# Two graph-convolution layers: sorted edges as four interleaved streams, one carry a group, streams joined at a layer's end

## The chip, the cores and the metric

The kernel runs on one core of a Trainium2 chip. The metric is the device time of one execution in microseconds; a small number of runs is summed up by their median. Times of single instructions come from one profiled execution.

## The reference

N = E = 50000 nodes and edges, D = 128 features, R = 8 edge types, L = 2 layers. `dst` is sorted ascending and denser at small values, `src` and the types are random.

```python
h = relu(layernorm(x))
for l in range(2):
    m = relu(h[src] + edge_attr)                       # one message per edge
    seg = etype * n + dst
    mean = segment_sum(m, seg) / maximum(count(seg), 1)
    h = einsum('rnd,rdo->no', mean.reshape(R, n, D), w[l]) + h @ root[l] + b[l]
    h = batch_norm(h, gamma[l], beta[l])
    if l == 0: h = relu(h)
out = x + h
```

## The kernel before

The kernel never forms the mean per type and node. For each edge it multiplies the message by the matrix of the edge's type, weights it with 1 / count, and sums over the edges of one node; the node rows then go to a table `acc[l]` in HBM.

**Tiles and groups.** A tile holds 127 edges in partitions 1 to 127. Partition 0 is kept for the open sum: edges of one node can run over the border of two tiles, and the sum that the tile before left open comes in as row 0. There are NT = 394 tiles; H = 4 of them are a group, and NG = 99 groups make a layer (the last group has two tiles). Tile t is in group t // 4, so the four tiles of a group are neighbours in the sorted edges, and each needs the open sum of the one before it.

**The edge stage** of a layer, by engine:

- GpSimd (`pool`) issues one indirect DMA per tile to gather h[src] into `hb` (`gather`, L540) and one per tile to scatter the 128 summed rows of a tile from `ob` to `acc` (`scatter`, L548). Rows that are not the end of a node's run go to spare rows of the table. The order is written out in `layers`: first LEAD = 22 groups (layer 0) or 9 groups (layer 1) of gathers, then scatters and gathers mixed so that the gathers are 7 groups ahead at the end (`gathers_before`). `hb` has 22 slots, `ob` has OB = 4. A second branch, for unsorted `dst`, uses scatters that add (`scatter_alone`); it does not run on this data.
- SyncE (`sp`) loads the edges' own rows into `xb` (L430) and, in layer 0, other rows that are needed later.
- VectorE: layer norm statistics in layer 0 (L755 to L773), `edge_sum` (L784, or L787 to L790 in layer 1), `by_type` (L800: eight copies of the group's messages, each masked to one type), `same_node` (L812: the 0/1 matrix that says which edge belongs to which row, times 1 / count).
- ScalarE, in a fixed order per round i: `message(i+1)` (L949), `products_out(i-1)` (L957, product sums out of PSUM into `yb`), `carry(i-2, 0..3)` (L969, four single copies of row 0, 1x128, from `ps_o` into row 0 of the next tile's `yb`, placed between the other work), `sums_out(i-2)` (L977, node sums from `ps_o` to `ob`, waits until an old scatter from that slot has landed) and, in layer 0, `root_of` and `normalised` (L928, L936, L941).
- TensorE, per round i: for each j of 4, `products(i, j)` (L1154, eight fp32 matmuls that add up in PSUM, each of them two instructions in the profile), and behind it `node_sums(i-1, j)` (L1171, one fp32 matmul with the `same_node` matrix, two instructions). Once a round it also does `types` (L1136, spreads the types) and `turn(i+2)` (L1129, transposes). `node_sums` of tile t waits for the carry of tile t-1, so the four tiles of a group are a chain TensorE, ScalarE, TensorE, ScalarE.

**The chunk stage** follows: 49 chunks of 1024 rows. SyncE loads `acc` (`table_dma`, L352) after all scatters have landed, TensorE makes h @ root (L1206) and transposes (L1196, L1220), VectorE adds the two (L854) and takes batch-norm statistics (L865), ScalarE scales and stores. The rows of the node table are loaded and turned ahead of `acc`. In layer 0 the result goes to `h1_tab`, from which layer 1 gathers; so layer 1's gathers start after the last chunk. After layer 1 a last pass normalises and adds x.

**Set-up.** Before the first group VectorE computes indices and the counts per node and type (L608 to L745). `slot` and `kill` are turned by TensorE (`cols`, L1086, four transposes a bank) into `ikey_t` and `idx_t` (L660, L661). At the end of it the reciprocal counts go through HBM (`inv_rows`) and come back as `inv_t`, which the first group needs.

Of the kernel before, what the change touches and what calls it, by code (L numbers as in the profile page):

```python
# [6 lines left out]
P = 128  # L7
FP32 = mybir.dt.float32
I32 = mybir.dt.int32
U32 = mybir.dt.uint32  # L10
# [31 lines left out]
def gnn_kernel(nc, x, src, dst, edge_attr, edge_type, weight, root, bias, gamma, beta, out):  # L42
# [21 lines left out]
    T = P - 1  # L64
# [29 lines left out]

    def tiles(g):
        return range(g * H, min(g * H + H, NT))

    ctx = ExitStack()
    with ctx:
# [49 lines left out]
        falls = sb("falls", [P, 1])  # L149
        zeros = early([P, ZW])  # L150
# [154 lines left out]
        carried = sem("carried")  # L305
        ob_ready = sem("ob_ready")
# [75 lines left out]
        def xb_parts(g):  # L382

            ts = tiles(g)
            a, w = ts[0], len(ts)
            if g == 0:
                return [(1, 113, 0, 1, 0), (113, P, 0, 1, 112), (0, P, 1, w - 1, T - 1)]
            if ts[-1] == NT - 1:
                return [(0, P, a, w - 1, T * a - 1), (0, ENDW, NT - 1, 1, T * (NT - 1) - 1)]
            return [(0, P, a, w, T * a - 1)]  # L390
# [5 lines left out]
        def _(sp):  # L396
# [27 lines left out]
            def edge_rows(g, l):  # L424
                gg = l * NG + g
                wait(sp, t_ready, gg - XB + 1)
                for lo, hi, t, w, e in xb_parts(g):
                    j = t - g * H
                    far = bass.AP(edge_attr.tensor, e * D, [[D, hi - lo], [T * D, w], [1, D]])
# [17 lines left out]
            for l in range(L):  # L447
# [71 lines left out]
        def _(pool):  # L519
# [16 lines left out]
            def gather(g, t, l):  # L536
                gg = l * NG + g
                if t == g * H:
                    wait(pool, tr_ps, gg - HB + 1)
                pool.indirect_dma_start(out=hb[:, gg % HB, t - g * H, :], out_offset=None, in_=(x, h1_tab)[l],  # L540
                                        in_offset=at(src_t[:, t:t + 1])).then_inc(got[gg % HB], 16)

            def scatter(g, t, l, add):
                gg = l * NG + g
                if t == g * H:
                    pool.wait_ge(ob_ready, gg + 1)
                how = {"compute_op": ALU.add, "bounds_check": N - 1, "oob_is_err": False} if add else {}
                pool.indirect_dma_start(out=acc[l], out_offset=at(idx_t[:, t:t + 1]), in_=ob[:, gg % OB, t - g * H, :],  # L548
                                        in_offset=None, **how).then_inc(scat_out[gg % OB], 16)

            def scatter_alone(g, t, l):

                gg = l * NG + g
                j = t - g * H
# [6 lines left out]
            def gathers_before(t, l):  # L561

                first, least = LEAD[l] * H, LAST_LEAD * H
                return min(NT, first + t * (NT - first) // (NT - least))

            pool.wait_ge(src_ready, 1)
            for t in range(gathers_before(0, 0)):
                gather(t // H, t, 0)

            def layers(put):  # L570
                for l in range(L):
# [3 lines left out]
                    else:  # L575
# [3 lines left out]
                        for t in range(gathers_before(0, l)):  # L579
                            gather(t // H, t, l)  # L580
# [691 lines left out]
```

## Time and profile before

| | |
|---|---|
| median of 3 runs | 2727.47 us (2726.88 to 2729.5) |
| the profiled execution: time, span | 2728.62 us, 2726.8 us |
| granted TensorE clock, mean over the span | 0.949 of full speed |
| TensorE busy | 2272.4 us (83%) |
| VectorE busy | 2106.1 us (77%) |
| ScalarE busy | 1080.8 us (40%) |
| GpSimd busy | 1577.1 us (58%), 1588 instructions |
| set-up | 0 to about 121 us |
| layer 0: edge stage, chunk stage | to 1074.6 us, to 1319.3 us |
| layer 1: edge stage, chunk stage | to 2351.4 us, to about 2543 us |
| last pass | to 2726.8 us |

Busy time is the time in which an engine worked on instructions; the shares are of the span. The stages' borders are the landing of the last scatter, the first gather of layer 1 and the last statistics of layer 1. A row of the timeline gives start, duration, engine, line, operation, tiles written and read, and in brackets how long the engine was idle before it and what ended that. "issue" as releaser means that nothing in the profile was waited for.

### The profile page before, as it was taken

What the parts mean: (1) busy time and instruction counts of PE and PEld (TensorE: products, weight loads), DVE (VectorE), ACT (ScalarE), POOL (GpSimd) and SP (SyncE); (2) the same over time, 40 slices, a digit from 0 to 9 for tenths busy, and PEclk for the clock granted to TensorE, in tenths of its full rate; (3) what the DMA queues carried; (4) which work ended last, traced back from release to release, by engine and by line L of the source; (5) the groups of instructions that cost most, each with busy time, mean ns of one, the idle gap of its engine ahead of it and who ended that gap; (6) DMA issues with size and microseconds to landing.
All of it is one profiled execution on the core that took longest, in us unless ns stands there. A gap on an engine that the chain in (4) does not pass through costs nothing.

```text
span 2726.8 us, 52868 instructions
## 1 busy us (share of the span) xinstructions
PE 2272.4 (83%) x19326; PEld 2186.3 (80%) x19326; DVE 2106.1 (77%) x5372; ACT 1080.8 (40%) x2685; POOL 1577.1 (58%) x1588
## 2 busy tenths in 40 slices
PE   1299999999999888777799988888888888899453
PEld 0199999999999888777699888888888888899342
DVE  8799999988897775777898777777777777477442
ACT  0155555555554444555232222222222222466442
POOL 6667777777777773000477777777777777300000
PEclk9999999999999888999899999999999999999655
DMA  9744444444443324999422222222222223589899
GB/s 339 267 131 154 140 151 149 134 136 141 136 134 119 97 84 133 315 320 321 145 81 78 79 76 78 73 79 73 76 77 76 78 74 95 174 298 321 266 314 302
DMA packets 237790, 430.55 MB, mean 158 GB/s; under 512 B 40909, under 2 KB 145956, under 8 KB 237527
## 3 DMA queue, kind: packets, MB, share of 16 engines
q1 hardware_dynamic: 163104, 237.95, 27.3%
q0 software_dynamic: 50432, 103.39, 12.5%
q10 hardware_dynamic: 23990, 85.76, 8.1%
q8 instruction: 158, 2.59, 0.4%
q14 instruction: 106, 0.86, 0.1%
HBM read 252.26 MB, written 174.68 MB: 157 GB/s over the span
## 4 chain that ended last, share of the span: by engine, by line
POOL 48%; PE 18%; issue 16%; DMA 6%; ACT 6%; DVE 5%; ACTq 1%; SPq 0%; POOLq 0%; DVEq 0%
POOL acc L548 25%; POOL arena L540 23%; PE ps_y L1154 6%; PE ps_o L1206 5%; PE ps_t L1196 3%; ACT chunk_mem L1018 3%; PE ps_s L1220 2%; DMA chunk_mem<-in_x_dram 2%; DMA out_dram<-chunk_mem 2%; DMA spare<-spill 1%; DVE chunk_mem L678 1%; PE ps_o L1171 1%; ACT ht L1007 1%; ACT arena L941 1%; DMA spill<-spare 1%
## 5 line engine op out<-in xcount | busy, mean ns | idle before, releaser
L1154 PE MATMUL ps_y<-arena 128*128 128x128 f32 x12608 | 1566.4, 278 | 88.1 <-DVE arena L800 88.0
L1154 PEld LDWEIGHTS ps_y<-arena 128*128 128x128 f32 x12608 | 1493.1, 194 | 102.9 <-DVE arena L800 102.8
L800 DVE SCALAR_TENSOR_TENSOR arena<-ps_s,arena 128x512 f32<-128x512 f32 x1584 | 960.1, 678 | 17.8 <-PE ps_y L1154 17.5
L548 POOL DMA_INDIRECT acc<-arena x788 | 782.3, 993 | 279.6 <-issue 236.0
L540 POOL DMA_INDIRECT arena<-h_rows,arena x394 | 397.8, 1010 | 365.9 <-DMA h_rows<-chunk_mem 246.1
L540 POOL DMA_INDIRECT arena<-in_x_dram,arena x394 | 394.9, 1002 | 126.6 <-issue 118.9
L969 ACT ACTIVATE arena<-ps_o 1x128 f32<-1x128 f32 x786 | 205.7, 262 | 436.2 <-PE ps_o L1171 401.6
L1171 PE MATMUL ps_o<-arena 128*128 128x128 f32 x1576 | 313.4, 281 | 40.5 <-ACT arena L969 38.4
L1171 PEld LDWEIGHTS ps_o<-arena 128*128 128x128 f32 x1576 | 240.6, 193 | 55.7 <-ACT arena L969 54.4
L949 ACT ACTIVATE arena<-ps_t 128x512 f32<-128x512 f32 x198 | 117.1, 591 | 320.2 <-PE ps_t L1129 319.4
L957 ACT ACTIVATE arena<-ps_y 128x512 f32<-128x512 f32 x198 | 117.7, 594 | 296.5 <-PE ps_y L1154 296.5
L1206 PE MATMUL ps_o<-root_sb,ht 128*128 128x128 f32 x1568 | 201.6, 283 | 38.6 <-ACT ht L1007 34.1
L1206 PEld LDWEIGHTS ps_o<-root_sb,ht 128*128 128x128 f32 x1568 | 187.9, 196 | 50.8 <-ACT ht L1007 46.1
L787 DVE TENSOR_TENSOR arena<-arena,bn_b 128x512 f32<-128x512 f32 (+1 forms) x99 | 69.4, 701 | 205.9 <-DMA arena<-h_rows,arena 205.7
L812 DVE TENSOR_SCALAR arena<-arena 128x128 f32<-128x128 f32 x788 | 219.8, 353 | 0.0
L854 DVE TENSOR_TENSOR chunk_mem<-chunk_mem,ps_o 128x512 f32<-128x512 f32 x196 | 134.3, 688 | 90.7 <-PE ps_o L1206 44.9
L977 ACT ACTIVATE arena<-ps_o 128x512 f32<-128x512 f32 x198 | 114.1, 576 | 131.8 <-DMA acc<-arena 130.5
L1129 PE MATMUL ps_t<-ident,arena 128*128 128x128 f32 x788 | 124.6, 281 | 48.8 <-DVE arena L790 40.2
L941 ACT ACTIVATE arena<-arena,nmr,rstd 128x128 f32<-128x128 f32 x394 | 161.0, 479 | 1.4 <-DVE nmr L773 1.4
L899 DVE TENSOR_TENSOR chunk_mem<-chunk_mem,ps_t 128x512 f32<-128x512 f32 x98 | 64.9, 686 | 115.3 <-DMA chunk_mem<-in_x_dram 63.2
L1129 PEld LDWEIGHTS ps_t<-ident,arena 128*128 128x128 f32 x788 | 84.0, 142 | 60.1 <-DVE arena L790 52.1
L1196 PE MATMUL ps_t<-ident,chunk_mem 128*128 128x128 f32 x784 | 106.5, 280 | 23.2 <-ACT chunk_mem L1018 20.8
(135 smaller groups left out, 1770.8 us busy)
## 6 DMA issues: line engine op xcount, KB each, us to landing
chunk_mem<-acc SPq DMA_DIRECT2D x98, 512.0 KB, 4.5
arena<-in_edge_attr_dram SPq DMA_DIRECT2D x194, 256.0 KB
chunk_mem<-in_x_dram SPq DMA_DIRECT2D x74, 448.0 KB, 5.0
acc<-arena ACTq DMA_DIRECT2D x28, 896.0 KB, 22.2
acc<-arena SPq DMA_DIRECT2D x28, 896.0 KB
h_rows<-chunk_mem ACTq DMA_DIRECT2D x49, 512.0 KB, 6.7
chunk_mem<-h_rows SPq DMA_DIRECT2D x49, 512.0 KB, 4.8
out_dram<-chunk_mem ACTq DMA_DIRECT2D x49, 448.0 KB, 4.4
```

Of the source, the lines that this page charges most:

```text
L540: pool.indirect_dma_start(out=hb[:, gg % HB, t - g * H, :], out_offset=None, in_=(x, h1_tab)[l], in_offset=at(src_t[:, t:t + 1])).then_inc ...
L548: pool.indirect_dma_start(out=acc[l], out_offset=at(idx_t[:, t:t + 1]), in_=ob[:, gg % OB, t - g * H, :], in_offset=None, **how).then_inc( ...
L800: ins = v.scalar_tensor_tensor(mk[:, gg % 2, r, 0:n], ps_type[gg % 2][:, 0:n], float(r), mt[:, gg % 2, 0:n], ALU.is_equal, ALU.mult)
L812: ins = v.tensor_scalar(sm[:, gg % SM, c], iota_f[:, :], ikey_t[:, t:t + 1], inv_t[:, t:t + 1], ALU.is_equal, ALU.mult)
L854: v.tensor_tensor(rows, rows, ps_o[q][:, :], ALU.add).then_inc(sum_ready, 1)
L941: ins = a_.activation(row, row, ACT.Relu, scale=rstd[:, g % 2, j:j + 1], bias=nmr[:, g % 2, j:j + 1])
L969: a_.activation(yb[0:1, n % 2, (t + 1) % H, :], ps_o[gg % 2][0:1, j * D:(j + 1) * D], ACT.Copy).then_inc(carried, 1)
L1129: last = te.transpose(ps_turn[:, j * D:(j + 1) * D], hb[:, gg % HB, j, :], ident[:, :])
L1154: last = te.matmul(ps_y[gg % 2][:, c], mk[:, gg % 2, r, c], w_sb[l][:, r * D:(r + 1) * D], start=r == 0, stop=r == R - 1)
L1171: te.matmul(ps_o[gg % 2][:, c], sm[:, gg % SM, c], yb[:, gg % 2, j, :], start=True, stop=True).then_inc(o_ps, 1)
L1196: last = te.transpose(ps_t[j // H][:, (j % H) * D:(j % H + 1) * D], xc[:, s, j, :], ident[:, :])
L1206: last = te.matmul(ps_o[q][:, j * D:(j + 1) * D], ht[:, c % 2, k:k + D], root_sb[:, l * D:(l + 1) * D], start=True, stop=True)
```

## The change

The sorted edges are cut into four streams of 99 neighbouring tiles: stream s has tiles s * 99 to s * 99 + 98 (the last stream has 97 tiles). Group g takes tile g of every stream, so its four tiles don't depend on each other, but each depends on the tile of the same stream in group g - 1. Groups 97 and 98 have three tiles. Then:

- one `carry` per group copies row 0 of all four tiles at once (1x512) from the group before; in group 0 it copies zeros. It stands behind `sums_out(i-2)` in ScalarE's order;
- TensorE does the four `node_sums` of a group together at the end of a round, after one wait for that carry;
- gathers, scatters and edge-row loads follow the new order of tiles (`ORDER`, `xb_parts`), with the same number of instructions;
- where a stream ends inside a node's run, its open sum has to be added to the row that the next stream wrote. `join_streams` waits at a layer's end until all scatters have landed and then issues three indirect DMAs that add (`compute_op=ALU.add`), one after the other, each with one row in bounds. SyncE's loads of `acc` wait for `joined` instead of `scat_out`; in layer 1, so does the first write to `ob`;
- the set-up computes the index of these rows: four more VectorE instructions, four more transposes (`cols(ps_o[1], agree)`), three copies into `join_t`.

```diff
     def tiles(g):
-        return range(g * H, min(g * H + H, NT))
+        return [s * NG + g for s in range(H) if s * NG + g < NT]
+
+    ORDER = [(g, t) for g in range(NG) for t in tiles(g)]
+
+    def sums_done(l, g):
+        return l * NT + sum(len(tiles(k)) for k in range(g + 1))
...
             def edge_rows(g, l):
...
-                    far = bass.AP(edge_attr.tensor, e * D, [[D, hi - lo], [T * D, w], [1, D]])
+                    far = bass.AP(edge_attr.tensor, e * D, [[D, hi - lo], [T * NG * D, w], [1, D]])
...
-                for s in range(OB):
-                    last = max(k for k in range((l + 1) * NG) if k % OB == s)
-                    sp.wait_ge(scat_out[s], 16 * tiles_done(last, OB))
+                sp.wait_ge(joined, 16 * (H - 1) * (l + 1))
...
+            def join_streams(l):
+
+                for s in range(OB):
+                    last = max(k for k in range((l + 1) * NG) if k % OB == s)
+                    pool.wait_ge(scat_out[s], 16 * tiles_done(last, OB))
+                for s in range(H - 1):
+                    wait(pool, joined, 16 * ((H - 1) * l + s))
+                    pool.indirect_dma_start(out=acc[l], out_offset=at(join_t[:, s:s + 1]), in_=ob[:, (l * NG + NG - 1) % OB, s, :],
+                                            in_offset=None, bounds_check=N - 1, oob_is_err=False,
+                                            compute_op=ALU.add).then_inc(joined, 16)
...
-                    for t in range(NT):
-                        for n in range(gathers_before(max(t - 1, 0), l), gathers_before(t, l)):
-                            gather(n // H, n, l)
-                        put(t // H, t, l)
+                    for n, (g, t) in enumerate(ORDER):
+                        for k in range(gathers_before(max(n - 1, 0), l), gathers_before(n, l)):
+                            gather(*ORDER[k], l)
+                        put(g, t, l)
+                    join_streams(l)
...
+            own.link(v.memset(agree[:, :, :], BIG))
+            own.link(v.tensor_tensor(goes_on[:, :].unsqueeze(2), dstf[:, :, T:P], dstf[:, :, P:P + 1], ALU.is_equal))
+            own.link(v.scalar_tensor_tensor(goes_on[:, :].unsqueeze(2), dstf[:, :, T:P], -BIG, goes_on[:, :].unsqueeze(2),
+                                            ALU.add, ALU.mult))
+            own.link(v.tensor_scalar(agree[:, :, 0:1], goes_on[:, :].unsqueeze(2), BIG, None, ALU.add))
             dve.sem_inc(cols_ready, 1)
...
+            for s in range(H - 1):
+                own.mark(v.tensor_copy(join_t[:, s:s + 1], ps_o[1][:, s * NG + NG - 1:s * NG + NG]))
+            own.join()
...
-            def carry(g, j, l):
-
-                t = g * H + j
-                if t >= NT - 1:
-                    return
-                gg = l * NG + g
-                n = l * NG + (t + 1) // H
-                act.wait_ge(o_ps, l * NT + t + 1)
-                act.wait_ge(yb_ready, n + 1)
-                a_.activation(yb[0:1, n % 2, (t + 1) % H, :], ps_o[gg % 2][0:1, j * D:(j + 1) * D], ACT.Copy).then_inc(carried, 1)
+            def carry(g, l):
+
+                gg = l * NG + g
+                w = len(tiles(g))
+                act.wait_ge(yb_ready, gg + 1)
+                to = yb[0:1, gg % 2, 0:w, :].rearrange("p w d -> p (w d)")
+                if g == 0:
+                    a_.activation(to, zeros[0:1, 0:w * D], ACT.Copy).then_inc(carried, 1)
+                else:
+                    act.wait_ge(o_ps, sums_done(l, g - 1))
+                    a_.activation(to, ps_o[(gg - 1) % 2][0:1, 0:w * D], ACT.Copy).then_inc(carried, 1)
...
                 for i in range(-3, NG + 2):
-                    if 0 <= i - 2:
-                        carry(i - 2, 0, l)
                     if 0 <= i + 1 < NG:
                         message(i + 1, l)
-                    if 0 <= i - 2:
-                        carry(i - 2, 1, l)
                     if l == 0 and i + 3 < NG:
                         root_of(i + 3)
-                    if 0 <= i - 2:
-                        carry(i - 2, 2, l)
                     if 0 <= i - 1 < NG:
                         products_out(i - 1, l)
                     if 0 <= i - 2:
-                        carry(i - 2, 3, l)
                         sums_out(i - 2, l)
+                    if 0 <= i - 1 < NG:
+                        carry(i - 1, l)
                     if l == 0 and i + 3 < NG:
                         normalised(i + 3)
...
-            def node_sums(g, j, l):
+            def node_sums(g, l):
+                gg = l * NG + g
+                pe.wait_ge(s_ready, gg + 1)
+                pe.wait_ge(carried, gg + 1)
+                wait(pe, ob_ready, gg - 1)
+                for j in range(len(tiles(g))):
+                    c = slice(j * D, (j + 1) * D)
+                    te.matmul(ps_o[gg % 2][:, c], sm[:, gg % SM, c], yb[:, gg % 2, j, :], start=True, stop=True).then_inc(o_ps, 1)
...
                     for j in range(H):
                         if 0 <= i < NG:
                             products(i, j, l)
-                        if j == min(1, len(tiles(i)) - 1 if 0 <= i < NG else 1) and 0 <= i + 2 < NG:
+                        if j == 1 and 0 <= i + 2 < NG:
                             types(i + 2, l)
                             turn(i + 2, l)
-                        if i >= 1:
-                            node_sums(i - 1, j, l)
+                    if i >= 1:
+                        node_sums(i - 1, l)
```

## Rows read from the trace of the kernel before

**Rows 1.** Busy time by stretch: five engines, TensorE's granted clock, DMA share, GB/s.
```profile
148.00:300.00 152.00, 151.34 (x1371) 149.00 (x1370) 148.43 (x484) 85.66 (x242) 116.34 (x118) 1.00 0.45 148
...
1074.60:1319.30 244.70, 193.04 (x1549) 175.36 (x1547) 185.40 (x632) 130.49 (x311) 0.01 (x1) 0.98 0.93 312
...
1365.60:2351.40 985.80, 875.29 (x7674) 847.70 (x7673) 742.84 (x1417) 256.56 (x679) 755.69 (x752) 0.99 0.26 77
```

**Rows 2.** Groups by line and shape: busy us, mean ns; idle before, releasers.
```profile
L548 POOL DMA_INDIRECT acc<-arena x788 | 782.3, 993 | 279.6 <-issue 236.0 <-ACT arena L977 43.5
...
L1171 PE MATMUL ps_o<-arena 128*128 128x128 f32 x1576 | 313.4, 281 | 40.5 <-ACT arena L969 38.4
...
L969 ACT ACTIVATE arena<-ps_o 1x128 f32<-1x128 f32 x786 | 205.7, 262 | 436.2 <-PE ps_o L1171 401.6 <-issue 13.4 <-ACT arena L957 0.4
...
L977 ACT ACTIVATE arena<-ps_o 128x512 f32<-128x512 f32 x196 | 113.4, 578 | 130.7 <-DMA acc<-arena 130.5
```

**Rows 3.** Groups by line, GpSimd alone, 300 to 1000 us.
```profile
L548 POOL DMA_INDIRECT acc<-arena x294 | 290.5, 988 | 89.5 <-issue 89.5
L540 POOL DMA_INDIRECT arena<-in_x_dram,arena x245 | 246.3, 1005 | 74.7 <-issue 74.1 <-PE ps_t L1129 0.6
```

**Rows 4.** Waits of GpSimd, 1300 to 2400 us: total us, times, longest.
```profile
POOL acc L548 <- ACT arena L977: 1.2, 4, 0.3
```

**Rows 5.** Timeline of GpSimd: start us, us, instruction, idle before.
```profile
147.57 1.01 POOL L548 DMA_INDIRECT acc<-arena  x1 [23.82 <-ACT arena L977]
...
1035.48 0.97 POOL L548 DMA_INDIRECT acc<-arena  x1 [4.93 <-ACT arena L977]
...
1072.21 0.97 POOL L548 DMA_INDIRECT acc<-arena  x1 [0.30 <-issue]
...
1319.29 0.98 POOL L540 DMA_INDIRECT arena<-h_rows,arena  x1 [246.10 <-DMA h_rows<-chunk_mem]
...
2349.15 0.97 POOL L548 DMA_INDIRECT acc<-arena  x1 [0.30 <-issue]
```

**Rows 6.** Timeline of VectorE and TensorE in the set-up.
```profile
5.98 0.48 DVE L617 MEMSET arena<- 128x512 f32 x1
...
13.63 0.15 DVE L636 TENSOR_SCALAR falls<-falls 128x1 f32<-128x1 f32 x1
...
20.32 1.06 PE L1086 MATMUL ps_y<-ident,arena 128*128 128x128 f32 x4
...
21.42 0.69 DVE L660 COPY arena<-ps_o 128x512 f32<-128x512 f32 x1 [1.10 <-PE ps_y L1086]
...
100.44 0.56 DVE L741 TENSOR_SCALAR chunk_mem<-chunk_mem 128x392 f32<-128x392 f32 x1 [4.36 <-issue]
```

**Rows 7.** Timeline of ScalarE: two `sums_out` of layer 0.
```profile
146.16 0.57 ACT L977 ACTIVATE arena<-ps_o 128x512 f32<-128x512 f32 x1
...
1034.64 0.57 ACT L977 ACTIVATE arena<-ps_o 128x512 f32<-128x512 f32 x1
```

**Rows 8.** Timeline of VectorE and TensorE behind the last gathers of layer 0.
```profile
1017.60 0.87 DVE L755 BATCH_NORM_STATS2 st<-arena 128x6 f32<-128x128 f32 x4 [2.63 <-DMA arena<-in_x_dram,arena]
...
1024.99 2.05 PE L1154 MATMUL ps_y<-arena 128*128 128x128 f32 x16 [0.74 <-DVE arena L800]
```

**Rows 9.** The chain that ended last, in order of time: start us, us, what.
```profile
1015.09 2.48 DMA arena<-in_x_dram,arena
...
1072.21 2.23 DMA acc<-arena
1074.57 3.61 DMA chunk_mem<-acc
```

**Rows 10.** Timeline of TensorE and VectorE at the starts of layer 1's two stages.
```profile
1337.95 6.19 PE L1154 MATMUL ps_y<-arena 128*128 128x128 f32 x32 [3.67 <-DVE arena L800]
...
2355.24 1.28 DVE L854 TENSOR_TENSOR chunk_mem<-chunk_mem,ps_o 128x512 f32<-128x512 f32 x2 [24.64 <-DMA chunk_mem<-acc]
...
2356.07 3.20 PE L1206 MATMUL ps_o<-root_sb,ht 128*128 128x128 f32 x16 [4.47 <-DVE chunk_mem L854]
```

More of the change, by code:

```diff
@@ L95, in tiles @@
     def tiles(g):
-        return range(g * H, min(g * H + H, NT))
+        return [s * NG + g for s in range(H) if s * NG + g < NT]
+    ORDER = [(g, t) for g in range(NG) for t in tiles(g)]
+    assert sorted(t for g, t in ORDER) == list(range(NT)) and tiles(0) == [s * NG for s in range(H)]
+    def sums_done(l, g):
+        return l * NT + sum(len(tiles(k)) for k in range(g + 1))
     ctx = ExitStack()
@@ L544, in scatter @@
                 gg = l * NG + g
-                if t == g * H:
+                if t == g:
                     pool.wait_ge(ob_ready, gg + 1)
                 how = {"compute_op": ALU.add, "bounds_check": N - 1, "oob_is_err": False} if add else {}
-                pool.indirect_dma_start(out=acc[l], out_offset=at(idx_t[:, t:t + 1]), in_=ob[:, gg % OB, t - g * H, :],
+                pool.indirect_dma_start(out=acc[l], out_offset=at(idx_t[:, t:t + 1]), in_=ob[:, gg % OB, t // NG, :],
                                         in_offset=None, **how).then_inc(scat_out[gg % OB], 16)
@@ L559, in scatter_alone, with gathers_before @@
                 scatter(g, t, l, True)
-            def gathers_before(t, l):
+            def gathers_before(n, l):
                 first, least = LEAD[l] * H, LAST_LEAD * H
-                return min(NT, first + t * (NT - first) // (NT - least))
+                return min(NT, first + n * (NT - first) // (NT - least))
+            def join_streams(l):
[7 more added lines that the diff above has]
+                                            compute_op=ALU.add).then_inc(joined, 16)
             pool.wait_ge(src_ready, 1)
-            for t in range(gathers_before(0, 0)):
-                gather(t // H, t, 0)
+            for g, t in ORDER[:gathers_before(0, 0)]:
+                gather(g, t, 0)
             def layers(put):
@@ L578, in layers @@
                             pool.wait_ge(h1_out[s], 16 * chunk_uses(last))
[L579 to L580 removed]
+                        for g, t in ORDER[:gathers_before(0, l)]:
+                            gather(g, t, l)
                         pool.wait_ge(acc_zero[1], 16 * ZN)
[L582 to L585 removed]
+                    for n, (g, t) in enumerate(ORDER):
[3 more added lines that the diff above has]
+                    join_streams(l)
             pool.wait_ge(flag_ready, 1)
@@ L652, in _ @@
             own.link(v.tensor_tensor(keep[:, :, :], kill[:, :, :], keep[:, :, :], ALU.mult))
-            own.link(v.tensor_tensor(kill[:, :, turned], keep[:, :, :], spare_row[:, :, :], ALU.add))
+            own.mark(v.tensor_tensor(kill[:, :, turned], keep[:, :, :], spare_row[:, :, :], ALU.add))
+            own.link(v.memset(agree[:, :, :], BIG))
[3 more added lines that the diff above has]
+            own.link(v.tensor_scalar(agree[:, :, 0:1], goes_on[:, :].unsqueeze(2), BIG, None, ALU.add))
             dve.sem_inc(cols_ready, 1)
@@ L737, in _ @@
                 slow.link(v.memset(ikey_t[0:1, :], -1.0))
+                slow.link(v.memset(tmp[:, 0:H - 1], BIG))
+                slow.link(v.tensor_copy(join_t[:, :], tmp[:, 0:H - 1]))
                 dve.wait_ge(cnt_got, 16 * FE)
@@ L973, in sums_out @@
                 w = len(tiles(g))
-                act.wait_ge(o_ps, l * NT + tiles(g)[-1] + 1)
+                act.wait_ge(o_ps, sums_done(l, g))
+                if gg == NG:
+                    act.wait_ge(joined, 16 * (H - 1))
                 if gg >= OB:
```

42 lines of the change are left out of this document (17 added, 25 removed).

## The prediction

> **What bounds the kernel now.** I read the busy time by stretch first. In the stretch from 148 to 300 us TensorE is busy 151.34 of 152 us with 1371 instructions [rows 1]. A group of four tiles costs it 64 product instructions, 8 for the node sums, 4 transposes and 4 spreads, 80 in all, so 17.1 groups went by in 152 us: 8.87 us a group. In the second edge stage (1365.6 to 2351.4 us) it does the same groups at 875 of 986 us busy, so something else holds the rhythm there [rows 1].
>
> The groups of instructions by shape say what. GpSimd issued 788 scatters of 993 ns; of the 279.6 us that it was idle before them 236.0 are "issue", the 0.3 us between one indirect DMA and the next, and 43.5 are waits for ScalarE's `sums_out` [rows 2]. Between 300 and 1000 us it issued 294 scatters and 245 gathers with next to no other idle time: 539 in 700 us, 1.30 us each, and 73.5 groups, so 9.5 us a group [rows 3]. That is slower than TensorE's 8.87. A layer has 788 of these DMAs, 1024 us at this rate. In layer 1 GpSimd's waits for `sums_out` come to 1.2 us [rows 4], and from its first gather at 1319.29 to the start of its last scatter at 2349.15 pass 1030 us [rows 5]: it is busy back to back, and nothing else matters to that layer's length. In layer 0 the gathers run ahead, the first scatter waits 23.82 us for the first group and starts at 147.57, and GpSimd then issues without a stall until the gathers are out. Behind them it waits again, 4.93 us in one place [rows 5]: the last six groups come at TensorE's pace.
>
> So what sets the end is: set-up, first group, GpSimd to about 1015 us, a tail of six groups at TensorE's pace, chunk stage, GpSimd for layer 1, chunk stage, end. The carries are on it in the two ends only. ScalarE's 786 carries cost it 205.7 us, and TensorE stands idle 40.5 us in front of the node sums in all [rows 2]; in the middle of a layer such idle time lies beside a slower GpSimd.
>
> **Edges that cost or give nothing.** The 786 copies of 1x128 (262 ns) become 198 copies of one partition by 512. The nearest row is the 128x512 copy out of PSUM, 578 ns [rows 2]; 198 of them are 114 us, so ScalarE's busy time falls by some 90 us. That is covered by GpSimd's pace in both layers. TensorE keeps its 32 products, 4 sums, 4 transposes a group; only their order changes. The loads of edge rows keep their number and size (another stride), the gathers and scatters theirs (another order). The new carry stands in ScalarE's queue behind `sums_out` of the group before, which waits for a scatter to land (130.5 us in all, [rows 2]). Behind it wait `normalised` on ScalarE and the node sums on TensorE. But before, the second carry of a group stood behind the same `sums_out`, and the node sum that needed it came in the middle of TensorE's round, not at its end; the new order has the more slack. If that cover went, TensorE could lose 9.5 - 8.87 = 0.6 us a group in layer 0 before GpSimd noticed.
>
> **Set-up, on the path.** VectorE is the chain here. It gets one 128x512 memset (0.48 us, as the one at L617), three operations on 128x4 (0.15 to 0.17 us, as L636) with 0.04 us between linked ones: 1.1 us. TensorE turns one more bank of four transposes ahead of the same semaphore; four of them took 1.06 us, about 0.9 us apart from the next four, and VectorE waited 1.10 us for them already, so 0.9 us more. Three copies of 128x1, which overlap, with a wait for them: 0.3 us [rows 6]. Sum +2.3 us; nothing if the 4.36 us of issue that precede L741 took them up, at most 3.5 with every gap doubled. The first scatter waits for the first group, so this moves the whole of layer 0.
>
> **First group.** `sums_out` no longer stands behind a carry. The first one started at 146.16, just behind a carry of some 0.27 us and its hand-off [rows 7]; the carry now comes after it. I take -0.5 us, between -0.6 and 0.
>
> **Tail of layer 0.** 394 tiles in four streams of 99 leave groups 97 and 98 with three tiles each, where they had four and two. The last gather of group 97 is one place earlier in GpSimd's list, 2.57 us; VectorE had waited 2.63 us for it, and TensorE then stood idle 0.74 us before 1024.99 [rows 8]. From 1024.3 I lay the rounds out anew at 8.87 / 80 = 0.11 us an instruction: products of four tiles 7.1 us, types and turn 0.7, sums 0.9; products of three tiles 5.4. Round 97 then ends at 1056.3 and round 98 at 1062.4. `sums_out` is done 0.9 us after a round, the carry 0.5 us later, the last three sums at 1064.6, the last `sums_out` at 1065.2. GpSimd scatters group 97 from 1063.2 and 98 from 1067.0 at 1.27 us each, the last one starting at 1069.6 instead of 1072.21. The start of 1072.21 is in [rows 5]. -2.6 us, between -4 and 0 (the clock can take it back). In layer 1 the same end gives nothing, since GpSimd hardly waits there [rows 4].
>
> **The joins, the main term.** At a layer's end GpSimd now waits until every scatter has landed, then issues three indirect adds, each waiting for the one before, and SyncE's loads of `acc` wait for the third. No accumulating DMA ran before. The nearest row is a plain scatter, 2.23 us from the start of its issue to landing; GpSimd resumes some 0.27 us after what releases it (L977 ended at 1035.21, the scatter began at 1035.48) [rows 5, 7, 9]. Below: three plain ones, 3 x 2.5 = 7.5 us. Above: the add has to read the old row first, for which a gather's way without its issue stands, 2.48 - 0.98 = 1.5 us [rows 9]: 3 x 4.0 = 12 us. Only one row of each is in bounds, so I stay nearer to the plain scatter: 3.1 us each, 9.3 us a layer, 18.6 us for both. Is it hidden? Before, the first load of `acc` was issued at 1074.57, 0.13 us after the last scatter landed, and VectorE had stood idle before the first rows of `acc` 24.64 us in layer 1 [rows 9, 10]: all that could run ahead had run. The chunk stage after it moves 312 GB/s at a DMA share of 0.93 in layer 0 [rows 1], so it makes up nothing.
>
> The Trainium skill (DMA: Bandwidth & Descriptors, "Anatomy of one DMA") gives about 2.0 us fixed for a DMA from GpSimd, most of it the receipt of the write, and "Latency and other measured facts" 0.8 us as the least HBM round trip. As an estimate by those figures a join with its read would take 2.8 + 0.27 us, 9.2 us a layer; the row of 2.23 us for a write agrees with the first figure, and no row here shows the second. The same page's rules for authors say that an accumulate reads its destination and writes it later with nothing held between, so these adds can't be overlapped with the scatters; that is the price this change pays.
>
> **Clock.** TensorE's idle time before the second chunk stage grows from 4.47 us to about 14. After an idle stretch 32 product instructions took 6.19 us (3.55 at 0.11 us each); part of such a slow start is there already, 16 in 3.20 us [rows 10]. +1 us, 0 to 4.
>
> **Sum.** 2.3 - 0.5 - 2.6 + 18.6 + 1 = +18.8 us. The profiled execution took 2728.6 us (span 2726.8), 1.1 us above the median, so I add to the median: 2727.5 + 18.8 = 2746.3 us. Low ends: 0 - 0.5 - 4 + 15 + 0 = +10.5, 2738. High ends: 3.5 + 0 + 24 + 4 = +31.5, 2759.
>
> **Rivals.** A, faster: the hand-offs between TensorE and ScalarE hold the rhythm. For it speaks TensorE's 40.5 us of idle time before L1171 and 436.2 us of ScalarE's before L969 [rows 2]. If all 40.5 us came back, and the joins still cost 18.8, the time would be 2706 us. Against it: GpSimd shows no stall for `sums_out` between 300 and 1000 us nor, but for 1.2 us, in layer 1 [rows 3, 4]. It would decide from the point where GpSimd's gaps are waits and not issue. Chance 0.06.
> B, no change: the joins are hidden behind work that layer's end has in any case; then 2.3 - 0.5 - 2.6 = -0.8, 2726.7 us. Against it the 24.64 us that VectorE stood idle. Chance 0.06.
> C, slower still: the sums, gathered at a round's end behind a carry that stands behind a scatter's landing, starve TensorE. At 1.5 us lost a group its round is 10.4 us against GpSimd's 9.5, so 0.9 x 90 groups = 80 us more, 2827 us. Chance 0.06.
> D: a join costs far more than a gather and a scatter together, 6 us or more: 36 us for both layers, 2764 us. Chance 0.07.
> My forecast has 0.75. Faster by over 0.2% (5.5 us, about what this kernel's runs can tell): 0.06; within: 0.06; slower: 0.88. Range 2738 to 2760.
>
> **What would show it.** Right: GpSimd's pitch stays 1.28 us and its wait for `sums_out` in mid-layer stays nil; layer 1 still lasts 1030 us from first gather to last scatter; three lone adds at each layer's end, about 3.1 us apart; the first scatter 1.8 us later; ScalarE's busy time down by some 90 us with no effect. Wrong: if the second edge stage is shorter, if adds overlap or take over 4 us, or if TensorE waits for L969's successor in every round.

## The result and the profile after

The changed kernel is slower: 2753.05 us median against 2725.91 us, ratio 1.0094 with a 95% interval of 1.0083 to 1.0105, which on 2725.9 us is 25.6 us (22.6 to 28.6). The forecast was +18.8 us and 2746; the direction and the mechanism held, the size was a quarter too small. The profiled execution of the changed kernel spans 2755.5 us, 28.7 us above the one before. All times taken from traces below are of single executions, and the last few microseconds of such a difference are chance. In the experiments a number of microseconds beside a ratio is that ratio taken on the kernel before, which ran again beside each set of them (2722.2 us beside e1 to e4, 2725.4 beside e5 to e8, 2725.7 beside e9 to e11). The changed kernel did not run again, so "less than the changed kernel" means less than its 25.6 us.

GpSimd's timeline of the changed kernel, the same places as in [rows 5], and the three adds behind the last scatter of layer 0:

```profile
150.95 1.00 POOL L556 DMA_INDIRECT acc<-arena  x1 [26.22 <-ACT arena L1011]
...
1031.82 0.99 POOL L548 DMA_INDIRECT arena<-in_x_dram,arena  x1 [0.31 <-issue]
...
1044.79 0.97 POOL L556 DMA_INDIRECT acc<-arena  x1 [3.92 <-ACT arena L1011]
...
1074.05 0.96 POOL L556 DMA_INDIRECT acc<-arena  x1 [1.14 <-ACT arena L1011]
...
1080.40 0.97 POOL L556 DMA_INDIRECT acc<-arena  x1 [0.30 <-issue]
1083.58 1.62 POOL L581 DMA_INDIRECT acc<-arena,join_t  x1 [2.21 <-DMA acc<-arena]
1087.29 1.57 POOL L581 DMA_INDIRECT acc<-arena,join_t  x1 [2.09 <-DMA acc<-arena,join_t]
1090.93 1.55 POOL L581 DMA_INDIRECT acc<-arena,join_t  x1 [2.07 <-DMA acc<-arena,join_t]
...
1335.84 1.02 POOL L548 DMA_INDIRECT arena<-h_rows,arena  x1 [243.35 <-DMA h_rows<-chunk_mem]
...
2367.72 0.97 POOL L556 DMA_INDIRECT acc<-arena  x1 [0.30 <-issue]
2370.93 1.61 POOL L581 DMA_INDIRECT acc<-arena,join_t  x1 [2.24 <-issue]
```

SyncE's timeline at the two ends shows when the loads of `acc` began:

```profile
1093.67 0.82 SPq L363 DMA_DIRECT2D chunk_mem<-acc  x2
...
2381.00 0.80 SPq L363 DMA_DIRECT2D chunk_mem<-acc  x2
```

Set side by side with the rows before, the 28.7 us split as follows.

| stretch | before | after | difference |
|---|---|---|---|
| start to first scatter | 147.57 | 150.95 | +3.4 |
| first scatter to last gather of layer 0 | 873.3 | 880.9 | +7.5 |
| last gather to last scatter of layer 0 | 51.3 | 48.6 | -2.7 |
| last scatter to first load of `acc`, layer 0 | 2.4 | 13.3 | +10.9 |
| that load to the first gather of layer 1 | 244.7 | 242.2 | -2.5 |
| first gather to last scatter of layer 1 | 1029.9 | 1031.9 | +2.0 |
| last scatter to first load of `acc`, layer 1 | 2.3 | 13.3 | +11.0 |
| that load to the end | 375.4 | 374.5 | -0.9 |

The two rows of the adds are three quarters of it. The chain that ended last shows the adds from inside, in layer 1 (start us, us, what):

```profile
2370.93 2.78 DMA acc<-arena,join_t
2373.76 0.86 issue
2374.62 2.78 DMA acc<-arena,join_t
...
2378.14 2.84 DMA acc<-arena,join_t
...
2381.00 3.63 DMA chunk_mem<-acc
```

From the start of its issue to landing an add takes 2.78 us, 0.55 more than the plain scatter of [rows 9], and GpSimd takes up its next instruction 0.91 us after that landing (2373.71 to 2374.62): 3.7 us from add to add. SyncE's load follows the last landing by 0.02 us here, and by 0.13 in [rows 9].

The groups by shape answer to [rows 2]. GpSimd's scatters and its gaps are as before; the gathers of layer 0 are busy 8.0 us longer, which comes up again below. ScalarE's carries are gone from in front of the node sums. The gathers before, and then the groups of the changed kernel:

```profile
L540 POOL DMA_INDIRECT arena<-in_x_dram,arena x394 | 394.9, 1002 | 126.6 <-issue 118.9
```

```profile
L556 POOL DMA_INDIRECT acc<-arena x788 | 783.3, 994 | 279.0 <-issue 236.5 <-ACT arena L1011 42.2 <-DMA acc<-arena 0.3
...
L548 POOL DMA_INDIRECT arena<-in_x_dram,arena x394 | 402.9, 1022 | 126.6 <-issue 118.9 <-DVE arena L649 6.8 <-PE ps_t L1159 0.9
L581 POOL DMA_INDIRECT acc<-arena,join_t x6 | 9.5, 1584 | 12.6 <-DMA acc<-arena,join_t 8.2 <-issue 2.2 <-DMA acc<-arena 2.2
```
```profile
L1184 PE MATMUL ps_y<-arena 128*128 128x128 f32 x12608 | 1508.2, 279 | 108.3 <-DVE arena L831 108.1
...
L1196 PE MATMUL ps_o<-arena 128*128 128x128 f32 x1576 | 209.1, 276 | 8.0 <-issue 7.8
```

TensorE's idle time before the node sums fell from 40.5 us [rows 2] to 8.0, so rival C (the sums starve TensorE) did not come about. The time came back in other waits for VectorE: before the products 108.3 us instead of 88.1, before the transposes 71.0 instead of 48.8. ScalarE's busy time fell by 77 us, from 1080.8 to 1003.7 (some 90 predicted), with no effect on the time.

### The profile page after: what moved, and what is told of

It is laid out like the page before. It is cut to its first block and busy times, and to the rows that moved or that the text cites. A ratio compares the mean times of both kernels' runs of the same rounds, so it can differ in the third digit from the quotient of the medians.

```text
span 2755.5 us, 51524 instructions
## 1 busy us (share of the span) xinstructions
PE 2264.2 (82%) x19330; PEld 2187.9 (79%) x19330; DVE 2105.6 (76%) x5380; ACT 1003.7 (36%) x2097; POOL 1597.4 (58%) x1594
## 5 line engine op out<-in xcount | busy, mean ns | idle before, releaser
L1184 PE MATMUL ps_y<-arena 128*128 128x128 f32 x12608 | 1508.2, 279 | 108.3 <-DVE arena L831 108.1
L1184 PEld LDWEIGHTS ps_y<-arena 128*128 128x128 f32 x12608 | 1465.3, 195 | 126.9 <-DVE arena L831 126.8
L831 DVE SCALAR_TENSOR_TENSOR arena<-ps_s,arena 128x512 f32<-128x512 f32 (+1 forms) x1584 | 960.1, 678 | 16.5 <-PE ps_y L1184 16.2
L548 POOL DMA_INDIRECT arena<-in_x_dram,arena x394 | 402.9, 1022 | 126.6 <-issue 118.9
L988 ACT ACTIVATE arena<-ps_y 128x512 f32<-128x512 f32 (+1 forms) x198 | 117.1, 591 | 444.9 <-PE ps_y L1184 444.7
L1011 ACT ACTIVATE arena<-ps_o 128x512 f32<-128x512 f32 (+1 forms) x198 | 117.8, 595 | 410.7 <-DMA acc<-arena 377.0
L980 ACT ACTIVATE arena<-ps_t 128x512 f32<-128x512 f32 (+1 forms) x198 | 116.2, 587 | 407.7 <-PE ps_t L1159 406.3
L843 DVE TENSOR_SCALAR arena<-arena 128x128 f32<-128x128 f32 x788 | 219.5, 358 | 0.0
L1196 PE MATMUL ps_o<-arena 128*128 128x128 f32 x1576 | 209.1, 276 | 8.0 <-issue 7.8
L1196 PEld LDWEIGHTS ps_o<-arena 128*128 128x128 f32 x1576 | 191.8, 192 | 9.8 <-issue 9.8
L1221 PE MATMUL ps_t<-ident,chunk_mem 128*128 128x128 f32 x784 | 104.9, 277 | 21.9 <-ACT chunk_mem L1047 19.2
L786 DVE BATCH_NORM_STATS2 st<-arena 128x6 f32<-128x128 f32 x394 | 85.3, 278 | 43.5 <-DMA arena<-in_x_dram,arena 43.4
```

The lines of the kernel that those rows point to most:

```text
L548: pool.indirect_dma_start(out=hb[:, gg % HB, t // NG, :], out_offset=None, in_=(x, h1_tab)[l], in_offset=at(src_t[:, t:t + 1])).then_inc(g ...
L831: ins = v.scalar_tensor_tensor(mk[:, gg % 2, r, 0:n], ps_type[gg % 2][:, 0:n], float(r), mt[:, gg % 2, 0:n], ALU.is_equal, ALU.mult)
L843: ins = v.tensor_scalar(sm[:, gg % SM, c], iota_f[:, :], ikey_t[:, t:t + 1], inv_t[:, t:t + 1], ALU.is_equal, ALU.mult)
L1011: a_.activation(ob[:, gg % OB, 0:w, :].rearrange("p w d -> p (w d)"), ps_o[gg % 2][:, 0:w * D], ACT.Copy).then_inc(ob_ready, 1)
L1184: last = te.matmul(ps_y[gg % 2][:, c], mk[:, gg % 2, r, c], w_sb[l][:, r * D:(r + 1) * D], start=r == 0, stop=r == R - 1)
L1196: te.matmul(ps_o[gg % 2][:, c], sm[:, gg % SM, c], yb[:, gg % 2, j, :], start=True, stop=True).then_inc(o_ps, 1)
```

## The experiments

**The adds, alone and taken away.** Theory 1 says that the adds are the price. Its rivals put part of the loss on the streams. First the kernel before with three adds of zero rows behind the last scatter of each layer:

```diff
+                for s in range(H - 1):
+                    wait(pool, joined, 16 * ((H - 1) * l + s))
+                    pool.indirect_dma_start(out=acc[l], out_offset=at(join_t[:, s:s + 1]), in_=zeros[:, s * D:(s + 1) * D],
+                                            in_offset=None, bounds_check=N - 1, oob_is_err=False,
+                                            compute_op=ALU.add).then_inc(joined, 16)
...
+                sp.wait_ge(joined, 16 * (H - 1) * (l + 1))
```

> The kernel before, with three indirect adds behind the last scatter of each layer, each waiting for the one before, and the loads of acc waiting for the third. They add zero rows to three rows of acc, so the output stays as it was. Theory 1 (the adds are the price of the change): before + 22 us, since in the changed kernel the way from the last scatter's start to the first load of acc grew from 2.36 to 13.27 us in layer 0 and from 2.30 to 13.28 us in layer 1; so 2748 us beside 2726. Rival (part of that wait belongs to the streams, or the chunk stage gives it back): under +16 us.

Measured: ratio 1.0074 (1.0059 to 1.009), +20.1 us (16 to 25). From the last scatter's start (1074.11) to the first load of `acc` (1087.39) it takes 13.3 us, as in the changed kernel. GpSimd's and SyncE's timeline of this kernel:

```profile
1074.11 0.97 POOL L549 DMA_INDIRECT acc<-arena  x1 [0.30 <-issue]
1077.28 1.62 POOL L574 DMA_INDIRECT acc<-arena,join_t  x1 [2.20 <-DMA acc<-arena]
1080.98 1.59 POOL L574 DMA_INDIRECT acc<-arena,join_t  x1 [2.08 <-DMA acc<-arena,join_t]
1084.64 1.56 POOL L574 DMA_INDIRECT acc<-arena,join_t  x1 [2.07 <-DMA acc<-arena,join_t]
...
1087.39 0.82 SPq L354 DMA_DIRECT2D chunk_mem<-acc  x2
```

Then the changed kernel without them:

```diff
-                    join_streams(l)
...
-                sp.wait_ge(joined, 16 * (H - 1) * (l + 1))
+                for s in range(OB):
+                    last = max(k for k in range((l + 1) * NG) if k % OB == s)
+                    sp.wait_ge(scat_out[s], 16 * tiles_done(last, OB))
```

> The changed kernel without the three adds of a layer (the open sums of streams 0 to 2 are left out of acc), the loads of acc waiting for the scatters again. Theory 1: 22 us less than the changed kernel, 2730 us, what is left over before being the set-up (+3.3) and the tail of layer 0 (-2.7) and no more than a few us of chance. Rival (the new order of gathers and edge rows slows GpSimd's pace, as the 7.5 us between first scatter and last gather of layer 0 suggest): 2738 us or more.

Measured: 1.0017 (1.0006 to 1.0029), +4.6 us over before, 21 us less than the changed kernel.

And without their set-up as well:

```diff
-            own.link(v.memset(agree[:, :, :], BIG))
...
-            for s in range(H - 1):
-                own.mark(v.tensor_copy(join_t[:, s:s + 1], ps_o[1][:, s * NG + NG - 1:s * NG + NG]))
...
-            cols(ps_o[1], agree).then_inc(cols_ps, 1)
```

> The same without the set-up for the adds as well (four VectorE instructions, four transposes, three copies). Theory 1: 3 us less than without the adds alone, 2723 to 2727 us, so at or a little under the kernel before: the four streams and the single carry are worth the 2.7 us of the tail and nothing else. Rival A of the prediction (the carries held the rhythm): 2700 us or less. Rival of the order: 2733 us or more.

Measured: 1.0006 (0.9994 to 1.0017), +1.6 us, no difference that these runs can tell. The three agree with each other: adds 20 to 21 us, set-up about 3 (not clear of noise), streams with the single carry none. Rival A of the prediction, the hand-offs as the rhythm, falls for this kernel.

**The waits between the adds.** The three rows are distinct unless one node's edges fill a whole stream, so on this data the adds need not wait for one another:

```diff
-                    wait(pool, joined, 16 * ((H - 1) * l + s))
```

> The changed kernel with the three adds of a layer issued one behind the other, without waiting for the one before. Theory 1: an add keeps GpSimd 1.6 us and the next one would follow after 0.3 us, instead of 3.7 us from start to start, so 2 x 1.8 us less a layer, 7 us in all: 2746 us beside 2753. Rival (the adds are slow because of the memory they go to, not because of the waits): no change.

Measured: 1.0066 (1.0052 to 1.0079), +18.0 us, 7.6 less than the changed kernel, as expected (7). The adds now start 1.9 us apart, and 9.7 us instead of 13.3 lie between the last scatter's start and the first load of `acc`:

```profile
1077.74 0.96 POOL L556 DMA_INDIRECT acc<-arena  x1 [0.30 <-issue]
1080.91 1.62 POOL L580 DMA_INDIRECT acc<-arena,join_t  x1 [2.21 <-DMA acc<-arena]
1082.84 1.58 POOL L580 DMA_INDIRECT acc<-arena,join_t  x1 [0.30 <-issue]
...
1087.45 0.82 SPq L363 DMA_DIRECT2D chunk_mem<-acc  x2
```

**GpSimd relieved.** If GpSimd's count of DMAs sets the pace, taking a quarter of them away must show it, and must show what the single carry is worth behind it. In both kernels every second gather became a plain load by SyncE; those tiles then hold the wrong rows.

```diff
+                wait(sp, tr_ps, gg - HB + 1)
+                for t in tiles(g):
+                    if (t - g * H) % 2:
+                        sp.dma_start(hb[:, gg % HB, t - g * H, :], bass.AP(x.tensor, t * 100 * D, [[D, P], [1, D]])).then_inc(plain_in[gg % XB], 16)
...
+                if (t - g * H) % 2:
+                    return
                 pool.indirect_dma_start(out=hb[:, gg % HB, t - g * H, :], out_offset=None, in_=(x, h1_tab)[l],
```

> The kernel before with GpSimd relieved: every second gather is a plain load of 128 consecutive rows of x by SyncE (those tiles compute with the wrong rows, in both layers). A layer then has 591 indirect DMAs for GpSimd, 7.7 us a group instead of 9.5 to 10.4, so TensorE's 8.87 us a group is the slower one. Theory 1 (GpSimd's count of DMAs sets both edge stages): layer 1's stage shrinks from 1032 us to about 900, layer 0's by some 30 to 50, together 2560 to 2600 us. Theory A of the prediction (hand-offs hold the rhythm): no large gain.

Measured: 0.9248 (0.9224 to 0.9272), 2522 us, where 2560 to 2600 was expected: both stages now run at TensorE's pace in their middle. Layer 1 takes 885.5 us from first gather to last scatter instead of 1029.9.

> The changed kernel with the same relief (every second gather a plain load, wrong rows in those tiles). This asks what the single carry is worth once GpSimd is no longer the bound. Theory 1: TensorE's round was full at 151.3 of 152 us with the single carries already, so there is nothing to gain in the middle either, and this kernel is slower than the relieved kernel before by the same 20 to 26 us. Rival: with GpSimd out of the way the carries' hand-offs show in the relieved kernel before (the 22 us that TensorE waited for them between 300 and 1000 us), and the difference is under 10 us or turns round.

Measured: 0.9257 (0.9234 to 0.928), 2524 us, where I had expected 20 to 26 us more than the relieved kernel before. Here theory 1's second half fell and the rival was right: the relieved changed kernel is level with the relieved kernel before, although it still pays the adds and the set-up. The busy time by stretch shows where the 20 us came from. In layer 0, relieved before (first fence) and relieved changed (second fence):

```profile
300.00:500.00 200.00, 199.23 (x1806) 196.35 (x1805) 193.92 (x635) 110.74 (x315) 126.00 (x129) 1.00 0.46 149
500.00:700.00 200.00, 199.16 (x1805) 196.03 (x1804) 193.68 (x625) 113.50 (x321) 125.73 (x129) 1.00 0.46 153
...
1600.00:1800.00 200.00, 200.00 (x1840) 199.73 (x1840) 181.02 (x345) 60.00 (x161) 136.18 (x137) 1.00 0.30 92
```
```profile
300.00:500.00 200.00, 200.00 (x1840) 199.73 (x1840) 197.63 (x643) 107.98 (x255) 131.14 (x132) 1.00 0.47 155
500.00:700.00 200.00, 200.00 (x1840) 199.73 (x1839) 197.58 (x648) 106.44 (x251) 130.00 (x130) 1.00 0.47 153
...
1600.00:1800.00 200.00, 200.00 (x1840) 199.73 (x1839) 182.01 (x346) 51.64 (x93) 135.11 (x137) 1.00 0.30 91
```

TensorE looks 99.6% busy in the first, but it gets through 1806 instructions in 200 us where the second gets through 1840. At 80 a group that is 8.86 us against 8.70. The 0.16 us a group make 16 us for 99 groups, and the timelines give the same (first to last scatter 861.8 us against 844.8). The two kernels differ here in how TensorE and ScalarE hand the open sums on, so I put the 0.16 us to the hand-offs; where in a round they arise was not measured. In the middle of layer 1, where ScalarE has less to do, both do 1840, and the layer takes 885.5 us from first gather to last scatter against 882.3. Together that is 20 us, and the adds and the set-up take it back.

**What makes GpSimd's instructions longer in layer 0.** The +7.5 us in the table did not go away with the adds: first scatter to last gather took 878.3 us without them and 878.2 in the streams alone, against 871.5 in the kernel before with adds. It is not idle time (the stretch less its DMAs is 205 to 207 us in all six) but the DMAs' own durations, 666 to 667 us for the 671 of them in the two kernels without streams so far and 672 to 677 in the four with. Two parts of the change were put into the kernel before by themselves; both mix up rows:

```diff
-                    far = bass.AP(edge_attr.tensor, e * D, [[D, hi - lo], [T * D, w], [1, D]])
+                    apart = 1
+                    if w == H:
+                        e, apart = T * g - 1, NG - 3
+                    far = bass.AP(edge_attr.tensor, e * D, [[D, hi - lo], [T * apart * D, w], [1, D]])
```

> The kernel before with one thing of the change: the edge rows of a group are loaded from four places 96 tiles apart instead of from four neighbouring tiles (wrong edge rows, same count and size). In the four profiles with streams the time from the first scatter to the last gather of layer 0 was 878 to 882 us, with the single indirect DMAs longer on the mean, against 871 and 873 us in the two without. If the stride of these loads does it: 878 us or more here. If not: 871 to 874. The total should move by no more than that, 0 to 8 us.

Measured: 0.9998 (0.9986 to 1.001); 872.3 us from first scatter to last gather. Not the stride.

```diff
+            def column(t):
+                return t % H * (NG - 1) + t // H if t < H * (NG - 1) else t
...
-                                        in_offset=at(src_t[:, t:t + 1])).then_inc(got[gg % HB], 16)
+                                        in_offset=at(src_t[:, column(t):column(t) + 1])).then_inc(got[gg % HB], 16)
...
-                pool.indirect_dma_start(out=acc[l], out_offset=at(idx_t[:, t:t + 1]), in_=ob[:, gg % OB, t - g * H, :],
+                pool.indirect_dma_start(out=acc[l], out_offset=at(idx_t[:, column(t):column(t) + 1]), in_=ob[:, gg % OB, t - g * H, :],
```

> The kernel before with one other thing of the change: gathers and scatters take the index columns in the order of four streams 98 tiles apart (sums go to wrong rows, every row is still written once). If the order of the columns or of the rows written makes GpSimd's indirect DMAs longer in layer 0: 878 us or more from the first scatter to the last gather. If not: 871 to 874 us. Total within 8 us of before.

Measured: 0.9987 (0.9975 to 0.9999); 871.4 us. Not the order alone either. The reverse, the kernel with the streams alone and both of these put back, for the scatters' `idx_t` too (`LINED[t]` is tile t's place in `ORDER`):

```diff
+                    apart = NG
+                    if w == H:
+                        e, apart = T * H * g - 1, 1
...
-                                        in_offset=at(src_t[:, t:t + 1])).then_inc(got[gg % HB], 16)
+                                        in_offset=at(src_t[:, LINED[t]:LINED[t] + 1])).then_inc(got[gg % HB], 16)
```

> The streams alone, without adds and set-up, but with index columns and edge rows taken from where the kernel before takes them (sums go to wrong rows): only the rounds of ScalarE and TensorE are the changed kernel's. Open is why the first scatter to last gather of layer 0 took 878 to 882 us in the four kernels with streams and 871 to 873 us in four without, when neither the stride nor the order alone did it. If the two together do: 871 to 874 us here. If the rounds of the engines do it (other neighbours in time for GpSimd's instructions): 878 us or more.

Measured: 1.0002 (0.9985 to 1.0019); 876.0 us, the DMAs' durations 670.2 us. That is some two thirds of the way from the kernels without streams (872.1 us on the mean) to the streams alone (878.2), so by this one profile most of the effect goes with the changed rounds of ScalarE and TensorE, not with where the DMAs read and write.

The traces say which DMAs are the long ones. The timeline of the changed kernel, GpSimd and VectorE, with one DMA of the usual length and two long ones (L843 is `same_node`, four instructions):

```profile
302.83 0.97 POOL L556 DMA_INDIRECT acc<-arena  x1 [0.30 <-issue]
...
304.11 1.19 POOL L548 DMA_INDIRECT arena<-in_x_dram,arena  x1 [0.31 <-issue]
304.35 1.11 DVE L843 TENSOR_SCALAR arena<-arena 128x128 f32<-128x128 f32 x4
...
312.02 1.40 POOL L548 DMA_INDIRECT arena<-in_x_dram,arena  x1 [0.31 <-issue]
312.48 1.11 DVE L843 TENSOR_SCALAR arena<-arena 128x128 f32<-128x128 f32 x4
```

A DMA is long when VectorE's `same_node` starts 0.14 to 0.56 us after it, and it then ends 0.92 to 0.96 us after that start: the later `same_node` comes, the longer the DMA. Between first scatter and last gather of layer 0 the 11 kernels with all their gathers have 512 DMAs over 1.1 us; 511 of them lie so, and of all 525 that lie so only 14 are shorter. The kernels with the old rounds have 28 to 37 of them, those with the new ones 49 to 65. In the kernel before the 37 are 11.2 us longer than 0.98 us each, in the changed one the 64 are 18.4 us longer: 7.2 of the 9.0 us between the two. So the new rounds let `same_node` meet GpSimd's DMAs more often. This is read from the traces alone: no run moved `same_node`, and why the rounds fall so, and by what way the one holds up the other, stays open.

**A version that beats both.** The stall behind the last gathers of layer 0 [rows 5] is there in both kernels. With the gathers further ahead it should go:

```diff
-    LEAD, LAST_LEAD = (22, 9), 7
+    LEAD, LAST_LEAD = (22, 9), 10
```

> The kernel before with its gathers 10 groups ahead of the scatters at a layer's end instead of 7 (LAST_LEAD 10). If GpSimd's count sets the edge stages and its only stalls are the 24 us before the first scatter and the 18 us behind the last gathers of layer 0, then 42 scatters (53 us) instead of 30 stand behind the last gather, as long as the 51 us that TensorE needs, and up to 17 us of the stall go: 2708 to 2715 us. Layer 1 has no stall there, so it stays at 1030 us. If TensorE's pace and not the late gathers makes the tail: no change.

Measured: 2716.5 us, 0.9962 (0.9948 to 0.9976), 10.4 us faster than before, a little less than expected. The list of waits of GpSimd over this kernel holds for `sums_out`:

```profile
POOL acc L548 <- ACT arena L977: 27.7, 5, 24.2
```

Before it was 43.5 us [rows 2]; what is left is the wait for the first group. From first to last scatter of layer 0 it is 910.0 us instead of 924.6.

> The changed kernel with both mends: LAST_LEAD 10 and the three adds of a layer issued without waiting for one another. By the same account 2742 - 14 = about 2728 us: as fast as the kernel before, but 15 us or more behind the kernel before with LAST_LEAD 10 alone, since the adds (14 us) and the set-up (3 us) stay and the carry saves nothing that GpSimd lets through.

Measured: 1.0031 (1.0019 to 1.0043), +8.4 us over before and 18.8 over the kernel before with the same lead. That is 2735 us against the 2728 expected: the greater lead gave 9.6 us here (18.0 in e4 less 8.4), not 14. The mends take 17 us off the changed kernel, but it does not reach the kernel before.

## Why the prediction was right, and where its sizes were off

**The sum.** By the experiments the 25.6 us are 20.1 for the adds (18.6 predicted), 3.0 for their set-up (2.3) and 1.6 for the streams (-3.1, from the first group and the tail), 24.7 together, each known to some 3 or 4 us. So the term furthest off is not the main one but the tail of layer 0, whose gain did not arrive.

**The bound.** Right. GpSimd's indirect DMAs set both edge stages: layer 1 lasts 1029.9 and 1031.9 us, and fewer of them shorten it by 144 us at once (e5). The carries were taken off the wrong engine.

**The joins.** Right in kind, too small: 18.6 us predicted, 21.9 in the trace, 20.1 measured alone (e1). The add itself was bounded well, 2.78 us against a plain 2.23 and 3.73 with a gather's way on top. What I had too low was GpSimd's return: I took 0.27 us, from one wait for ScalarE in the tail, but between a landing and the next add lie 0.91 and 0.74 us in the chain above (2373.71 to 2374.62, 2377.40 to 2378.14). Three such returns a layer make up the 1.6 us by which the joins cost more. My rows held the larger value too: the first `sums_out` ended at 146.73 and the first scatter started at 147.57, 0.84 us later [rows 5, 7]. So it is not simply short after ScalarE and long after a DMA; what sets it was not tested. The Trainium skill (DMA: Bandwidth & Descriptors, "Anatomy of one DMA" and "Latency and other measured facts") had given 2.8 us for the add by my estimate, 2.0 fixed and 0.8 for the read. The trace agrees with the sum, 2.78, better than with its parts, 2.23 and 0.55, so some of that is luck; neither section has a figure for the time from a landing to GpSimd's next instruction. That the adds could not be hidden was right: VectorE stood idle 35.76 us before the first rows of `acc` in layer 1 (below) instead of 24.64, and the stage behind them took 242.2 us in layer 0 after 244.7 before. The full waits between the adds were worth 7.6 us of it (e4).

**Set-up, first group, clock.** The timeline of VectorE and TensorE in the changed kernel, to be held against [rows 6, 10]:

```profile
103.00 0.56 DVE L772 TENSOR_SCALAR chunk_mem<-chunk_mem 128x392 f32<-128x392 f32 x1 [4.40 <-issue]
...
129.72 6.79 PE L1184 MATMUL ps_y<-arena 128*128 128x128 f32 x32 [6.10 <-DVE arena L831]
...
2384.65 1.28 DVE L885 TENSOR_TENSOR chunk_mem<-chunk_mem,ps_o 128x512 f32<-128x512 f32 x2 [35.76 <-DMA chunk_mem<-acc]
...
2385.49 3.58 PE L1231 MATMUL ps_o<-root_sb,ht 128*128 128x128 f32 x16 [20.00 <-DVE chunk_mem L885]
```

+2.3 and -0.5 us predicted for the first two, +3.4 in the trace. VectorE reached the operation of L741 at 103.00 instead of 100.44, 2.6 us later, close to the sum of 2.3; from there to the first products, where the reciprocal counts go through HBM and back, it took 0.7 more in that execution, and the first 32 products took 6.79 us instead of 6.08. Taking the set-up away gave 3.0 us (e2 against e3). The gain of the first group is there: from the end of these products to the first scatter it is 14.44 us instead of 15.04 (132.53 to 147.57 before). The clock was to cost 1 us: TensorE stood idle 20.0 us before the second chunk stage, not 14, and its first 16 products took 3.58 us instead of 3.20, at a granted clock of 0.55 instead of 0.60 over them, mostly the lower of its two levels (1.2 GHz) in both. So the clock cost 0.4 us: most of the slow start was there before.

**Tail.** -2.6 us predicted, -2.7 in the trace. I had laid out group 97's scatters from 1063.2 and the last one at 1069.6; the trace has 1074.05 and 1080.40, both 10.8 us later, as the last gather was 10.9 us later. That the -2.7 hits the -2.6 is in part luck: last gather to last scatter took 51.3 us in the kernel before but 53.7 to 54.8 in e1, e7 and e8, and 47.5 to 49.1 in the five kernels with new rounds and the old lead, so the gain is nearer to 5 us. The stretch before it took it back: first to last scatter of layer 0 took 924.6 to 926.2 us in these four kernels without streams and 925.2 to 929.5 in the five with.

**What was missing.** The longer DMAs of layer 0: first scatter to last gather took 876 to 882 us in the kernels with new rounds and 871 to 873 in those with the old ones (old lead). The prediction had the gathers and scatters cost nothing, since only their order changed. Their number stayed, their length did not. The rows shown did not tell of it; the trace of the kernel before did, with 37 DMAs over 1.1 us, each beside `same_node`.

**A reading that was wrong, at no cost.** I took 151.34 of 152 us busy as a full round of TensorE, and concluded that the carries give nothing in mid-layer. The conclusion holds for this kernel, since GpSimd is slower, but the round was not full: 8.70 us is full, 8.87 had the hand-offs in it (e5, e6). Rival A's price of 40.5 us was also not the right one; some 20 us, 17 of them in layer 0, is what lies there once GpSimd lets it through, which made the changed kernel level with the one before (e6), not faster.

## What to carry to other kernels

Before a chain between two engines is shortened, ask for the engine that is busy back to back with its issue gaps counted: here GpSimd at 58% busy was the bound, and TensorE at 83% was not. A reduction that is closed by DMAs at a stage's end costs their whole latency there, one after the other, and the issuing engine's return on top: here 11 us a layer for three. Judge whether an engine is full by its instructions per microsecond against its best stretch, not by its busy share.

## What the runs showed of the hardware

- An indirect add with one row in bounds keeps GpSimd 1.58 us, a plain scatter of 128 rows 0.97 us; it lands 2.78 us after its start, the plain one after 2.23.
- GpSimd started its next instruction 0.74 and 0.91 us behind a landing that it waited for (layer 1's adds), SyncE within 0.15 us [rows 9]. After ScalarE's `sums_out` it was 0.27 us in the tail and 0.84 us at the first scatter.
- The same 671 indirect DMAs of layer 0 took 665 to 667 us in the four kernels with the old rounds and 670 to 677 us in the five with the new ones (e9 and e10, with another lead, left out); in layer 1 no such difference is seen. The longer ones there, 1.1 to 1.5 us instead of 0.98, are those that began 0.14 to 0.56 us before the four TENSOR_SCALAR of `same_node` on VectorE; they ended 0.92 to 0.96 us after that start (511 of 512).
